# A two-layer graph network: 21 dense blocks in place of 22, and gathers that begin with half a step

## The edit

`DENSE` is 21, so the dense pieces are 168 and the gathered steps begin with step 20 (`FIRST`), one earlier. Block 20 begins in the middle of step 20, so of that step only the second half is gathered, multiplied, copied and turned; counts of half steps go through `halves_before`. In the last step the last group of 512 edges is padding of weight zero, and its four gathers are left out; its matmuls stay, on what the buffer holds. `LISTS` keeps the loops of the first stage at 22 lists.

```diff
--- before.py
+++ after.py
@@ -52,7 +52,8 @@
 SIGN_RING = 4
 W0_PIECES = D // P + 3 + 2 + 1
 ROWS_AHEAD = 14
-DENSE = 22
+DENSE = 21
+LISTS = DENSE + DENSE % 2
 FIRST = DENSE - 1
 PIECES = 8
 PAIRS = 8
@@ -107,7 +108,7 @@
 
     for n in range(4):
         step(at(n), at(n - 2) if n >= 2 else None, True)
-    for lo, hi, dense in ((2, DENSE // 2, True), (DENSE // 2, STEPS // 2, False)):
+    for lo, hi, dense in ((2, LISTS // 2, True), (LISTS // 2, STEPS // 2, False)):
         with eng.Fori(lo, hi) as it:
             step(Step(it * 2, 0, it), Step(it * 2 - 2, 0, it - 1), dense)
             step(Step(it * 2 + 1, 1, it), Step(it * 2 - 1, 1, it - 1), dense)
@@ -118,6 +119,11 @@
 def first_piece(s):
 
     return -(-(s - FIRST) * DENSE * PIECES // (STEPS - FIRST))
+
+
+def halves_before(s, half):
+
+    return max((s - FIRST) * 2 + half - 1, 0)
 
 
 def made_before(k):
@@ -368,7 +374,7 @@
         den = Mlp("d", maxb, chunk_max[:, :, :].rearrange("p j f -> p (j f)")[:, 0:HID1], hT[:, HC1:HC0, :],
                   xn_b[0][:, :], xn_b[1][:, :].rearrange("p (c n) -> p c n", c=KC), out_b[1],
                   stats_d, mv_d, std_d, rstd_d)
-        list_d = nc.dram_tensor("list_d", [DENSE, P, SLOTS * 2], I32).ap()
+        list_d = nc.dram_tensor("list_d", [LISTS, P, SLOTS * 2], I32).ap()
 
 
         keys_in, dn_in, win_in, u_in = sem("keys_in"), sem("dn_in"), sem("win_in"), sem("u_in")
@@ -530,7 +536,7 @@
             def edges(s):
 
                 i = s - FIRST
-                wait(sp, msg_ps, (i - 1) * 2)
+                wait(sp, msg_ps, halves_before(s - 1, 0))
                 wait(sp, wonehot_ready, i - 1)
                 for out, name in ((src_t, "src_s"), (dst_t, "dst_s"), (w_t, "w_s")):
                     sp.dma_start(out[s % 2][:, :], t[name][s]).then_inc(edge_in[s % 2], 16)
@@ -561,9 +567,9 @@
                 pipelined(sp, phase1, each(last1))
 
                 for j in range(2):
-                    store_list(at(DENSE - 2 + j))
+                    store_list(at(LISTS - 2 + j))
                 for j in range(2):
-                    sp.wait_ge(list_out[j], DENSE // 2 * 16)
+                    sp.wait_ge(list_out[j], LISTS // 2 * 16)
                 sp.wait_ge(onehot_ready, STEPS)
                 edges(FIRST)
                 load_list(0)
@@ -639,7 +645,7 @@
 
             def phase1(s, m, dense):
 
-                wait(pool, list_in[s.par], s.uses * 16 if dense else DENSE // 2 * 16)
+                wait(pool, list_in[s.par], s.uses * 16 if dense else LISTS // 2 * 16)
                 wait(pool, ell_used, s.i - 1)
                 pool.tensor_copy(ell_idx[s.par][:, :], idx_f[:, bass.ds(s.i, 1), :]
                                  .rearrange("p a j -> p (a j)")).then_inc(ell_idx_ready, 1)
@@ -663,10 +669,10 @@
             def phase2(s):
                 i = s - FIRST
                 pool.wait_ge(edge_in[s % 2], i // 2 * 48 + 48)
-                for half in range(2):
-
-                    last_row = wait_for_bound(msg_ps, i * 2 - 1 + half, NP - 1)
-                    for g in range(half * 4, half * 4 + 4):
+                for half in range(1 if i == 0 else 0, 2):
+
+                    last_row = wait_for_bound(msg_ps, i * 2 - 2 + half, NP - 1)
+                    for g in range(half * 4, min(half * 4 + 4, GROUPS - (s == STEPS - 1))):
                         for c in range(COLS):
                             pool.indirect_dma_start(gath[g][:, c, :], None, x1_d,
                                                     bass.IndirectOffsetOnAxis(
@@ -805,13 +811,14 @@
             def messages(s, half):
 
                 i = s - FIRST
-                if half == 0:
+                if half == 0 or i == 0:
                     pe.wait_ge(wonehot_ready, i + 1)
                     wait(pe, msg_added, i)
-                else:
-                    pe.wait_ge(msg_copied, i * 2 + 1)
+                if half == 1:
+                    wait(pe, msg_copied, halves_before(s, 1))
                 for g in range(half * 4, half * 4 + 4):
-                    pe.wait_ge(gath_in[g], i * 16 * COLS + 16 * COLS)
+                    if s < STEPS - 1 or g < GROUPS - 1:
+                        pe.wait_ge(gath_in[g], (i + half) * 16 * COLS)
                 for c in range(COLS):
                     for q in range(4):
                         g = half * 4 + q
@@ -823,11 +830,12 @@
 
                 i = s - FIRST
                 pe.wait_ge(select1_ready, i + 1)
-                pe.wait_ge(msg_copied, i * 2 + 2)
+                pe.wait_ge(msg_copied, halves_before(s + 1, 0))
+                lo = 1 if i == 0 else 0
                 for k in range(KC):
-                    for half in range(2):
+                    for half in range(lo, 2):
                         mm = pe.matmul(msgb[:, k * WIDE:(k + 1) * WIDE], msg_nat[half][:, k * P:(k + 1) * P],
-                                       select[s % 2][:, half, :], start=(half == 0), stop=(half == 1))
+                                       select[s % 2][:, half, :], start=(half == lo), stop=(half == 1))
                 mm.then_inc(msgT_ps, 1)
 
             def pairs(b):
@@ -956,7 +964,8 @@
                     if j == 1 and m >= DENSE:
                         turn_x1_2(gat, m - DENSE, m)
                     if j == 2:
-                        messages(s, 0)
+                        if s > FIRST:
+                            messages(s, 0)
                         if m >= DENSE:
                             first2(gat, m - DENSE)
                     if j == 4 and m >= DENSE:
@@ -1073,7 +1082,7 @@
 
             def copy_messages(s, half):
                 i = s - FIRST
-                act.wait_ge(msg_ps, i * 2 + half + 1)
+                act.wait_ge(msg_ps, halves_before(s, half) + 1)
 
                 wait(act, msgT_ps, i)
                 act.activation(msg_nat[half], msgb[:, 0:D], ACT.Copy).then_inc(msg_copied, 1)
@@ -1137,7 +1146,7 @@
                         keep_adjacency(b, r)
                     if r == 7:
                         keep_sums(b)
-                    if j == 2:
+                    if j == 2 and s > FIRST:
                         copy_messages(s, 0)
                     if r == 1 and b >= 1:
                         deviation2(den, b - 1, den.h1_var, den.h1_std)
@@ -1289,7 +1298,7 @@
             settle()
             red(bad[0:1, 2:3], late_f, AX.X, ALU.add)
 
-            ts(bad[0:1, 5:6], start[0:1, DENSE:DENSE + 1], float(FIRST * STEP), None, ALU.is_lt)
+            ts(bad[0:1, 5:6], start[0:1, DENSE:DENSE + 1], float(FIRST * STEP + STEP // 2), None, ALU.is_lt)
 
 
             dve.wait_ge(nxt_ps, 1)
@@ -1373,7 +1382,7 @@
 
                 i = s - FIRST
                 dve.wait_ge(edge_in[s % 2], i // 2 * 48 + 48)
-                wait(dve, msg_ps, i * 2)
+                wait(dve, msg_ps, halves_before(s, 0))
                 tt(dloc[:, :].rearrange("p (g c) -> p g c", c=COLS),
                    dst_t[s % 2][:, :].rearrange("p (g c) -> p g c", c=COLS),
                    base_f[:, s * GROUPS:(s + 1) * GROUPS].unsqueeze(2).to_broadcast([P, GROUPS, COLS]),
```

## The program it belongs to

```python
# layer 0: sums, maxima and means of edge_attr by dst, then an MLP
x = _layernorm(x + _L0_gnn_ref(x, edge_attr_96, ...), axis=-1)
# layer 1
msgs = v[src] * edge_weight[:, None]
agg = jax.ops.segment_sum(msgs, dst, num_segments=v.shape[0])
h = agg + epsilon * v
h = jax.nn.relu(_layer_norm(h @ w1.T + b1, g1, beta1))     # 256 -> 512
h = jax.nn.relu(_layer_norm(h @ w2.T + b2, g2, beta2))     # 512 -> 256
x = _layernorm(x + h, axis=-1)
```

## Where the time went without the edit

| | before |
|---|---|
| median of 3 runs | 2227.24 us (2226.74 to 2230.52) |
| the profiled execution: time, span | 2224.21 us, 2222.4 us |
| TensorE matmul busy | 1945.4 us, 88% of the span |
| VectorE busy | 1701.9 us, 77% |
| GpSimd busy | 1599.8 us, 72% |
| ScalarE busy | 504.8 us, 23% |
| mean granted TensorE clock | 0.979 of full speed |
| second stage, 1600 to 1800 us: matmul busy | 187.41 us of 200 |
| the same stretch: VectorE, GpSimd busy | 149.71 us, 142.69 us |
| the same stretch: share of DMA engines | 0.35 |

### Profiler output for the unedited kernel

One profiled execution on the slowest core, in us unless ns is written; L12 is line 12 of the kernel. 1 busy time (PEld: TensorE's weight loads), 2 busy tenths in 40 slices (PEclk: granted clock), 3 DMA queues, 4 the chain that ended last, 5 costly groups with the idle time before them and its releaser, 6 DMA issues.

```text
span 2222.4 us, 48819 instructions
## 1 busy us (share of the span) xinstructions
PE 1945.4 (88%) x18354; PEld 1750.8 (79%) x18354; DVE 1701.9 (77%) x2915; ACT 504.8 (23%) x1462; POOL 1599.8 (72%) x1426
## 2 busy tenths in 40 slices
PE   0178999989999999789999999999999999999996
PEld 0168888888888888778888888888887878888885
DVE  6777888888888888467777777778677877787674
ACT  5011212212221222112222222222222222222221
POOL 7687878787787776177777777677677777677770
PEclk9999999999999999899999999999999999999999
DMA  7676777676776766233333333333333333333330
GB/s 236 187 228 214 245 239 251 222 255 223 236 233 219 252 215 213 72 103 104 107 105 110 105 106 108 96 107 108 98 95 105 100 103 106 93 106 103 100 100 19
DMA packets 200272, 334.79 MB, mean 151 GB/s; under 512 B 58220, under 2 KB 152447, under 8 KB 200124
## 3 DMA queue, kind: packets, MB, share of 16 engines
q0 software_dynamic: 78208, 215.83, 32.5%
q1 hardware_dynamic: 114860, 110.54, 15.3%
q10 hardware_dynamic: 7056, 6.43, 0.8%
HBM read 386.88 MB, written 14.31 MB: 181 GB/s over the span
## 4 chain that ended last, share of the span: by engine, by line
PE 64%; DVE 14%; issue 7%; DVEq 6%; POOL 5%; DMA 2%; ACT 2%; SPq 0%; POOLq 0%; ACTq 0%
PE segB L870 18%; PE hidA L749 10%; PE hidB L749 9%; PE zb L781 7%; DVEq L1209 5%; POOL arena L671 4%; PE segA L818 4%; PE segA L726 3%; PE hidA L856 3%; PE hidB L856 2%; PE maxb L898 2%; PE zb L886 2%; PE segB L738 2%; PE segA L829 1%; DVE arena L1515 1%
## 5 line engine op out<-in xcount | busy, mean ns | idle before, releaser
L671 POOL DMA_INDIRECT arena<-x_d,src_t x896 | 912.5, 1018 | 374.5 <-issue 269.0
L651 POOL DMA_INDIRECT arena<-attr_in,ell_idx x392 | 589.3, 1503 | 148.2 <-issue 100.0
L870 PEld LDWEIGHTS segB<-by_node,x_sb 128*128 128x128 f32 x4312 | 491.1, 193 | 19.3 <-issue 12.4
L870 PE MATMUL segB<-by_node,x_sb 128*128 128x128 f32 x4312 | 497.6, 276 | 4.0 <-ACT by_node L1100 3.9
L1515 DVE TENSOR_TENSOR arena<-arena 128x3072 f32<-128x3072 f32 x98 | 250.7, 2558 | 7.7 <-issue 0.4
L781 PE MATMUL zb<-first_layer,hT 128*128 128x256 f32 x784 | 179.1, 382 | 3.0 <-ACT hT L1040 3.0
L781 PEld LDWEIGHTS zb<-first_layer,hT 128*128 128x128 f32 x784 | 146.5, 192 | 21.3 <-issue 3.1
L856 PE MATMUL hidA<-arena 128*128 128x98 f32 x848 | 119.4, 286 | 27.3 <-DVE arena L1449 22.0
L856 PEld LDWEIGHTS hidA<-arena 128*128 128x128 f32 x848 | 109.0, 199 | 40.2 <-issue 21.9
L1100 ACT ACTIVATE by_node<-hidA 128x392 f32<-128x392 f32 x176 | 87.9, 499 | 200.2 <-PE hidA L856 200.1
L1414 DVE TENSOR_TENSOR arena<-arena,segA 128x320 f32 x28 | 13.7, 488 | 151.2 <-PE segA L829 150.9
(11 more groups left out here) (234 smaller groups left out, 3718.8 us busy)
## 6 DMA issues: line engine op xcount, KB each, us to landing
arena<-attr_in SPq DMA_DIRECT2D x98, 768.0 KB
arena<-x_d,src_t POOLq DMA_INDIRECT x896
arena<-attr_in,ell_idx POOLq DMA_INDIRECT x392
xT_b<-xT_in SPq DMA_DIRECT2D x49, 128.0 KB
xn_b<-x_in SPq DMA_DIRECT2D x49, 128.0 KB
x_d<-x_sb ACTq DMA_DIRECT2D x49, 128.0 KB
y_out_d<-onehot SPq DMA_DIRECT2D x49, 128.0 KB
rinv_b<-rinv_d SPq DMA_DIRECT2D x49, 48.0 KB
```

The lines of the kernel that those rows point to most:

```text
L651: pool.indirect_dma_start(ell[s.par][:, j * CHUNK * EF:(j + 1) * CHUNK * EF], None, t["attr"], bass.IndirectOffsetOnAxis(ap=ell_idx[s.par] ...
L671: pool.indirect_dma_start(gath[g][:, c, :], None, x1_d, bass.IndirectOffsetOnAxis(ap=src_t[s % 2][:, g * COLS + c:g * COLS + c + 1], axis= ...
L870: mm = pe.matmul(aggb[:, k * P:(k + 1) * P], x1_sb[:, q, k * P:(k + 1) * P], adj[:, q, :], start=(q == order[0] and k == 0), stop=(q == or ...
```

## On the chip

The edit saved 1.4% of the run time.

| | before | after |
|---|---|---|
| median | 2228.83 us (2226.74 to 2230.52, 4 runs) | 2194.39 us (2190.90 to 2199.39, 4 runs) |
| ratio to before | | 0.9858, 95% interval 0.9843 to 0.9873 |
| the profiled execution: time, span | 2224.21 us, 2222.4 us | 2197.13 us, 2195.3 us |
| TensorE matmul busy | 1945.4 us | 1914.8 us |
| GpSimd busy | 1599.8 us | 1615.3 us |

The kernel is faster by 1.4%. The ratio fits that set (0.9857 of its median); the four runs of the kernel before in the table lie 2.7 us higher, and differences of a few us from the kernel after are uncertain by as much.

The account below looks back on a forecast made before the run. TensorE was taken to set the pace, but not by much, with GpSimd's gathers left no slack on average after the change. 2227.2 - 36 (block and pauses) + 4 (waits for gathers) = 2195 us, range 2186 to 2209.

Parts of the forecast that it names:

- TensorE with its pauses sets the pace before: Gathered steps: GpSimd stood still 53.0 us for TensorE, TensorE waited only 2.5 us for a gather.
- The block gives 36 us (33.7 us of matmuls, 2 us of pauses): TensorE: 36.1 us of dense sums and adjacency leave, 2.4 us of messages and turn come, some 2 us of pauses go.
- The 12 added gathers, 16 us, and the 36 us shorter stage use up GpSimd's slack: GpSimd: 16 gathers added, 4 dropped; 52 us together against 53 us of slack, so none left on average.
- The lost slack costs some 4 us, late in the stage: TensorE waits for gathers some 4 us in all; GpSimd's step of 42.3 us against some 42 us of TensorE's.
- GpSimd starts half a step ahead, which helps: Gathered stage: the early start helps GpSimd without slack, as does a last step shorter by four gathers; no size given.
- The way to a slower kernel, with the 12 gathers added on top and all of GpSimd's waits kept: Gathers limit throughout, adding 16 us, with all 53 us of waits kept as half-buffer stalls: about 2243 us; chance of slower 0.04.

Follow-up runs that it names:

- that set: The unchanged kernel before, run beside the experiments on one chip: 2226.18 us (2221.10 to 2228.57, 19 runs).

## Afterwards

### Why the prediction was right in sum, with its waits for gathers three times too small

The prediction was 2195 us, as 2227.2 less 36 us for the block, plus 4 us of waits for gathers. The time was 2194.39 us. The main cause is the dense block that left TensorE's path. To see its worth alone, the gathers of one group of four were left out in every step of both kernels (28 gathers a step in place of 32, all matmuls kept), so that nobody waited for a gather; between these two thinned kernels the change is worth 44.0 us (2226.20 against 2182.20 us). Of these, 12.2 us are lost because the gathers, back to back now, hold TensorE up (2182.20 against 2194.39 us), which leaves 31.8 us.

**TensorE with its pauses sets the pace before: right, as far as the runs can tell.** The kernel before had 53.0 us in which GpSimd waited for TensorE. With an eighth of its gathers left out it took 2226.20 us, against 2226.18 us with all of them. The two profiled executions are 4.0 us apart, so a small price of the gathers before the change is not ruled out.

**The block gives 36 us (33.7 us of matmuls, 2 us of pauses): near, and too small by the medians.** The thinned kernel after lies 39 to 47 us below the kernel before, by its interval, at a median of 44 us. The matmuls were priced well: between the profiled executions of the two thinned kernels, matmul busy time falls by 35.6 us (1942.5 to 1906.9) and the span by 35.8 us (2218.4 to 2182.6); between those of the kernels before and after, with all their gathers, matmul busy time falls by 30.6 us. But the first thinned execution, at 2220.24 us, was one of the three fastest of ten, whose median is 6 us above it, and the second, at 2184.45 us, the slowest of four. Part of the rest may go with the granted clock (mean over the span, as a share of full speed): the ten executions of the thinned kernel before had 0.970 to 0.977, the four of the thinned kernel after 0.975 to 0.980. The four of the ten with 0.974 or more have a median of 2220.54 us, 38.3 us above the thinned kernel after. Four runs don't settle it, so the block's worth is 36 to 44 us, and where in that range stays open.

**The 12 added gathers, 16 us, and the 36 us shorter stage use up GpSimd's slack: right.** Its waits for TensorE fell from 53.0 to 9.3 us, 43.7 us of the 52 foreseen, and 152 gathers went into each 200 us of the middle and late stage, one in 1.32 us.

**The lost slack costs some 4 us, late in the stage: wrong in size, and in part in place.** It costs 12.2 us. The step that failed was to weigh a gathered step of 42.3 us on GpSimd against "some 42 us" of TensorE's and to call that a draw; the quotient given for TensorE, 1,205 us over 28.5 steps, is itself 42.3 us, and 32 gathers of 1.32 us are 42.2 us. With the gathers thinned, TensorE passes 17 steps of messages in 714.9 us, 42.05 us each; in the changed kernel 16.5 steps take 700.7 us, 42.47 us each. In the same stretch GpSimd's gathers start 1.324 us apart, 42.4 us for 32, so they set the pace. The difference of 0.42 us over 28.5 steps is 12 us, the whole loss. It isn't only late: in the profiled executions the changed kernel is 2.6 us behind the thinned one near 1200 us, 8.8 us near 1670 us and 12.7 us at the last messages.

**GpSimd starts half a step ahead, which helps: right, and it had no price in the sum.** With the block removed alone, step 20 gathered whole and the padding too, 928 gathers in place of 908, the kernel took 2211.36 us, so that the block gave 14.8 us, less than half of the gain. Without the head start of half a step TensorE was 13.7 us later than in the changed kernel by the end of the first three steps (1106.7 against 1093.0 us), and 14.3 us later at the last messages (2168.6 against 2154.3 us). With the gathers changed alone, 22 blocks kept, the kernel took 2221.72 us: the same trims are worth 4.5 us where GpSimd has slack, and 17.0 us where it has none.

**The way to a slower kernel, with the 12 gathers added on top and all of GpSimd's waits kept: didn't happen.** That path needed these waits to be stalls that a faster TensorE would not remove. They were waits for TensorE, and they went when TensorE had less to do.

That the sum came out within 1 us is partly luck: by the medians 8 us too little gained (44.0 against 36) and 8 us too little lost (12.2 against 4) cancel. By the profiled executions the block gives 35.8 us, as foreseen, and the price of the gathers rises by 8.7 us, from 4.0 to 12.7 us; both ways it is well over 4 us.

The Trainium skill, page "DMA: Bandwidth & Descriptors", section "Anatomy of one DMA — SWDGE (gpsimd) path", puts a fixed cost of about 2.0 us on a DMA issued by GpSimd, most of it completion latency. The trace agrees in size: a gather here takes 2.8 us in the median from its issue to its landing; how much of that is completion no run here shows. With 1.32 us between two gathers about two are on their way at once, so in this kernel that latency is not what a further gather costs; the 1.32 us of GpSimd's time is.

### What to carry to other kernels

When work moves from the engine that sets the pace to one with slack, compare the slack with the work added plus the time by which the stage shrinks: here 16 + 36 us against 53 us left nothing, and a step of 42.4 us on the second engine against 42.05 us on the first cost 12 us in all. To learn what such a balance costs, thin the second engine's work in both kernels: 0.0 us before and 12.2 us after, by the medians, is the loss, free of the block's own worth. Give the second engine a head start where it has no slack: a trim of it that was worth 4.5 us before the move was worth 17.0 us together with it, most of it (13.7 us in the profiled executions) in the first three steps.

### What had not been expected

- TensorE's waits for data from a gather are named only in small part in the waits view: 6.4 us named in the kernel after, while the idle time of the messages' weight loads, put down to "issue", was 23.9 us, and 12.8 us with the gathers thinned. A look at the named wait alone would have priced the loss at half.
- A gather's share of the chain that ended last is not its price. In the kernel before, the gathers held 35.8% of the chain between 940 and 1180 us, and leaving out an eighth of them changed the median by 0.0 us. In the kernel after they held 35.0% of it there, and near 1200 us only 2.6 us of the 12.7 us was lost. Where two engines run level, the chain can go by either.
- The time that GpSimd is busy with a gather does not depend on the pressure: its median was 998 to 1002 ns in all six kernels, with 784 to 928 gathers, and the DMA engines were busy for at most 0.39 of any full stretch of the stage read here.
